# Graph attention on Trainium2: one product for both parts of the carried sums, and loaded comparison matrices in the second layer

## What was changed

In the first layer the high part of the carried sums is copied for partitions 96 to 127 only, and the low part goes to partitions 64 to 95 of the same tile; `prev_col` holds the previous destination in row 95 as well as in row 127, so that `carry` has two rows that can hold ones and one product takes both parts. In the second layer the comparison matrices are loaded from `ends_dram` in place of the row of destinations, and the comparisons on VectorE are gone. The copies of the carried sums in the second layer and in `gine` are cut to partitions 96 to 127.

```diff
@@ -335,7 +335,9 @@
                 sp.wait_ge(prev_set[0], 1)
                 sp.dma_start(k.prev_col[P - 1:P, 1:T], k.dst_dram[0:T - 1, P - 1:P].rearrange("t a -> a t"))\
                     .then_inc(prev_in[0], 16)
-                sp.wait_ge(prev_in[0], 16)
+                sp.dma_start(k.prev_col[P - 33:P - 32, 1:T], k.dst_dram[0:T - 1, P - 1:P].rearrange("t a -> a t"))\
+                    .then_inc(prev_in[0], 16)
+                sp.wait_ge(prev_in[0], 32)
 
                 sp.wait_ge(last_set[0], 1)
                 sp.dma_start(w1n[P - 1:P, 1, :], z_bias[:, :]).then_inc(last_in[0], 16)
@@ -721,7 +723,8 @@
         dst_row = ring("dst_row", [P, P])
         ends = ring("ends", [P, 2, P], F32R)
         msg, y, expd = (ring(n, [P, HC]) for n in ("msg", "y", "expd"))
-        msg_hi, msg_lo, sums_hi, sums_lo = (ring(n, [P, HC], F32R) for n in ("msg_hi", "msg_lo", "sums_hi", "sums_lo"))
+        msg_hi, msg_lo, sums = (ring(n, [P, HC], F32R) for n in ("msg_hi", "msg_lo", "sums"))
+        hi_rows, lo_rows = slice(P - 32, P), slice(P - 64, P - 32)
         et_hi, et_lo = (ring(n, [P, MC, P], F32R) for n in ("et_hi", "et_lo"))
         fix = ring("fix", [P, D])
         src_ps, dst_ps, turn_ps, w2_ps = k.psum[0:4]
@@ -807,8 +810,7 @@
                     pe.wait_ge(zero_set[0], 1)
                 if item.follows(1):
                     pe.wait_ge(sum_lo_set.at(item - 1), sum_lo_set.count(item - 1))
-                pe.matmul(to, ends[s][:, 1, :], sums_hi[(s + PER - 1) % PER][:, :], start=False, stop=False)
-                pe.matmul(to, ends[s][:, 1, :], sums_lo[(s + PER - 1) % PER][:, :], start=False, stop=True)\
+                pe.matmul(to, ends[s][:, 1, :], sums[(s + PER - 1) % PER][:, :], start=False, stop=True)\
                     .then_inc(sum_ps.at(item), 1)
 
             def turn(item):
@@ -855,8 +857,10 @@
 
             def hi_of_sums(item):
                 s = item.slot(PER)
+                if not item.follows(1):
+                    act.wait_ge(zero_set[0], 1)
                 act.wait_ge(sum_ps.at(item), sum_ps.count(item))
-                act.activation(sums_hi[s][:, :], sum_bank[item.slot(2)][:, :], ACT.Copy)\
+                act.activation(sums[s][hi_rows, :], sum_bank[item.slot(2)][hi_rows, :], ACT.Copy)\
                     .then_inc(sum_hi_set.at(item), 1)
 
             def exp_of(item):
@@ -922,8 +926,8 @@
 
         @block.vector
         def _(dve):
-            for t in (sums_hi, sums_lo):
-                last = dve.memset(t[PER - 1][:, :].bitcast(F32), 0.0)
+            for t in sums:
+                last = dve.memset(t[:, :].bitcast(F32), 0.0)
             last.then_inc(zero_set[0], 1)
 
             def segments(item):
@@ -954,7 +958,8 @@
             def lo_of_sums(item):
                 s = item.slot(PER)
                 dve.wait_ge(sum_hi_set.at(item), sum_hi_set.count(item))
-                dve.tensor_tensor(sums_lo[s][:, :], sum_bank[item.slot(2)][:, :], sums_hi[s][:, :].bitcast(F32), ALU.subtract)\
+                dve.tensor_tensor(sums[s][lo_rows, :], sum_bank[item.slot(2)][hi_rows, :],
+                                  sums[s][hi_rows, :].bitcast(F32), ALU.subtract)\
                     .then_inc(sum_lo_set.at(item), 1)
 
             def whole(item):
@@ -1687,7 +1692,7 @@
     TPER = 2 * PER
     ctx, sb, sem = phase(nc, "gat2_messages")
     with ctx:
-        rows_in, same_set, msg_set = sem("rows_in", PER), sem("same_set"), sem("msg_set")
+        rows_in, msg_set = sem("rows_in", PER), sem("msg_set")
         sum_ps, sum_set, zero_set = sem("sum_ps"), sem("sum_set"), sem("zero_set")
         own_set, y_set, sums_set, ve_set, rstd_set, shift_set = (
             sem("own_set"), sem("y_set"), sem("sums_set"), sem("ve_set"), sem("rstd_set"), sem("shift_set"))
@@ -1696,8 +1701,8 @@
         def ring(name, slots, shape, dt=F32):
             return [sb(f"{name}{s}", shape, dt) for s in range(slots)]
 
-        x_own, fix, dst_row = (ring(n, PER, [P, 2, w]) for n, w in (("x_own", D), ("fix", D), ("dst_row", P)))
-        same, carry = (ring(n, TPER, [P, P]) for n in ("same", "carry"))
+        x_own, fix = (ring(n, PER, [P, 2, D]) for n in ("x_own", "fix"))
+        ends = ring("ends", PER, [P, 2, 2, P])
         msg = ring("msg", 3, [P, D])
         sums = ring("sums", 2, [P, D])
         stats, ve, rstd, shift = (ring(n, PER, [P, w]) for n, w in (("stats", 6), ("ve", 2), ("rstd", 2), ("shift", 2)))
@@ -1710,12 +1715,12 @@
                 s = item.slot(PER)
                 two = bass.ds(tile(item, 0).index(), 2)
                 x_rows, fix_rows = (of[two, :, :].rearrange("t p d -> p t d") for of in (k.x_own_dram, k.fix_dram))
-                nodes = k.dst_dram[two, :].rearrange("(a t) e -> a (t e)", a=1).broadcast_to([P, 2 * P])
+                ends_rows = k.ends_dram[two, :, :].rearrange("t p n -> p t n")
                 if item.follows(PER):
                     sp.wait_ge(y_set.at(tile(item - PER, 1)), y_set.count(tile(item - PER, 1)))
                 sp.dma_start(x_own[s][:, :, :], x_rows).then_inc(rows_in.at(item), 16)
                 sp.dma_start(fix[s][:, :, :], fix_rows).then_inc(rows_in.at(item), 16)
-                sp.dma_start(dst_row[s][:, :, :].rearrange("p t e -> p (t e)"), nodes).then_inc(rows_in.at(item), 16)
+                sp.dma_start(ends[s][:, :, :, :].rearrange("p t n e -> p t (n e)"), ends_rows).then_inc(rows_in.at(item), 16)
 
             each_item(sp, T // 2, PER, (0, load))
 
@@ -1743,12 +1748,18 @@
 
         @block.tensor
         def _(pe):
+            def pair(item):
+                return Item(item.i, item.c // 2, PER)
+
+            def ends_of(item):
+                return ends[pair(item).slot(PER)][:, item.c % 2, :, :]
+
             def sum_up(item):
                 pe.wait_ge(msg_set.at(item), msg_set.count(item))
-                pe.wait_ge(same_set.at(item), same_set.count(item))
+                pe.wait_ge(rows_in.at(pair(item)), rows_in.count(pair(item), 48))
                 if item.follows(3):
                     pe.wait_ge(y_set.at(item - 3), y_set.count(item - 3))
-                pe.matmul(sum_bank[item.slot(3)][:, 0:D], same[item.slot(TPER)][:, :], msg[item.slot(3)][:, :],
+                pe.matmul(sum_bank[item.slot(3)][:, 0:D], ends_of(item)[:, 0, :], msg[item.slot(3)][:, :],
                           start=True, stop=False)
 
             def sum_before(item):
@@ -1756,7 +1767,7 @@
                     pe.wait_ge(zero_set[0], 1)
                 if item.follows(1):
                     pe.wait_ge(sum_set.at(item - 1), sum_set.count(item - 1))
-                pe.matmul(sum_bank[item.slot(3)][:, 0:D], carry[item.slot(TPER)][:, :],
+                pe.matmul(sum_bank[item.slot(3)][:, 0:D], ends_of(item)[:, 1, :],
                           sums[(item.slot(2) + 1) % 2][:, :], start=False, stop=True)\
                     .then_inc(sum_ps.at(item), 1)
 
@@ -1775,8 +1786,10 @@
             def copy_sums(j):
                 def stage(item):
                     t = tile(item, j)
+                    if not item.follows(1):
+                        act.wait_ge(zero_set[0], 1)
                     act.wait_ge(sum_ps.at(t), sum_ps.count(t))
-                    act.activation(sums[t.slot(2)][:, :], sum_bank[t.slot(3)][:, 0:D], ACT.Copy)\
+                    act.activation(sums[t.slot(2)][P - 32:P, :], sum_bank[t.slot(3)][P - 32:P, 0:D], ACT.Copy)\
                         .then_inc(sum_set.at(t), 1)
                 return stage
 
@@ -1793,20 +1806,12 @@
 
         @block.vector
         def _(dve):
+            dve.memset(sums[0][:, :], 0.0)
             dve.memset(sums[1][:, :], 0.0).then_inc(zero_set[0], 1)
 
-            def segments(item):
+            def own(item):
                 s = item.slot(PER)
                 dve.wait_ge(rows_in.at(item), rows_in.count(item, 48))
-                for j in range(2):
-                    t = tile(item, j)
-                    if t.follows(TPER):
-                        dve.wait_ge(sum_ps.at(t - TPER), sum_ps.count(t - TPER))
-                    same_and_carry(dve, t, k, dst_row[s][:, j, :], same[t.slot(TPER)][:, :], carry[t.slot(TPER)][:, :])\
-                        .then_inc(same_set.at(t), 1)
-
-            def own(item):
-                s = item.slot(PER)
                 for j in range(2):
                     t = tile(item, j)
                     dve.scalar_tensor_tensor(x_own[s][:, j, :], fix[s][:, j, :], k.ps2[:, bass.ds(t.index(), 1)],
@@ -1845,7 +1850,7 @@
                 dve.scalar_tensor_tensor(shift[s][:, :], stats[s][:, 1:6:3], -1.0, rstd[s][:, :], ALU.mult, ALU.mult)\
                     .then_inc(shift_set.at(item), 1)
 
-            each_item(dve, T // 2, PER, (0, segments), (2, variance), (0, own), (1, make_y(0)), (1, make_y(1)), (2, shift_of),
+            each_item(dve, T // 2, PER, (2, variance), (0, own), (1, make_y(0)), (1, make_y(1)), (2, shift_of),
                       (1, y_sums))
 
 
```

## The computation

```python
def _gat_conv(x, edge_index, W, att_src, att_dst, bias, heads, out_ch, concat):
    ...
    p = jnp.exp(e - m[dst])
    denom = jax.ops.segment_sum(p, dst, num_segments=n)
    alpha = p / denom[dst]
    out = jax.ops.segment_sum(h[src] * alpha[..., None], dst, num_segments=n)
    out = out.reshape(n, heads * out_ch) if concat else out.mean(axis=1)
    return out + bias

h = (x - mu) / jnp.sqrt(var + LN_EPS) * ln_w + ln_b
h = jax.nn.elu(_gat_conv(h, edge_index, W1, att_src1, att_dst1, b1, H1, C1, True))
h = _gat_conv(h, edge_index, W2, att_src2, att_dst2, b2, 1, D, False)
x = _layernorm(x + h)
...
msg = jax.nn.relu(x[src] + edge_attr)
z = x + jax.ops.segment_sum(msg, dst, num_segments=N)
x = _layernorm(x + _layernorm(x + relu(relu(z @ W1 + b1) @ W2 + b2)))
```

## Where the time went without the edit

| | before |
|---|---|
| time, median of 3 runs | 3695.89 us (3695.43 to 3709.24) |
| profiled execution, its own time | 3676.64 us |
| span of the profile | 3674.9 us |
| PE / PEld busy | 3117.1 us (85%) / 2629.3 us (72%) |
| DVE / ACT / POOL busy | 2900.6 us (79%) / 2246.3 us (61%) / 2408.6 us (66%) |
| PE busy, 2340 to 2930 us (first layer, rows with an edge) | 573.41 of 590 us |
| PE / DVE / POOL busy, 3105 to 3300 us (second layer) | 125.87 / 157.23 / 136.21 of 195 us |
| DMA share and rate, 3105 to 3300 us | 0.68, 215 GB/s |

### One profiled run, no edit

One profiled execution on the slowest core, in us unless ns is written; L12 is line 12 of the kernel. 1 busy time (PEld: TensorE's weight loads), 2 busy tenths in 40 slices (PEclk: granted clock), 3 DMA queues, 4 the chain that ended last, 5 costly groups with the idle time before them and its releaser, 6 DMA issues. The chain is left out here.

```text
span 3674.9 us, 67244 instructions
## 1 busy us (share of the span) xinstructions
PE 3117.1 (85%) x18439; PEld 2629.3 (72%) x18439; DVE 2900.6 (79%) x5977; ACT 2246.3 (61%) x4514; POOL 2408.6 (66%) x2429
## 2 busy tenths in 40 slices
PE   0899999999999999999999994499999801667986
PEld 0688888888888888888888884388888700336775
DVE  3588888888888888888888886788888655876887
ACT  0677777777777777777777773255555400664554
POOL 0577776767767677767777772266666573776886
PEclk8899999999999999999999997699999955998999
DMA  2333333333333333333433332134443332764443
GB/s 56 105 121 125 129 133 127 121 123 131 131 128 121 124 132 130 128 121 124 138 130 121 124 125 75 51 115 117 119 122 119 101 96 78 222 208 136 147 151 99
DMA packets 280905, 450.15 MB, mean 122 GB/s; under 512 B 34568, under 2 KB 195899, under 8 KB 280712
## 3 DMA queue, kind: packets, MB, share of 16 engines
q1 hardware_dynamic: 247882, 366.78, 29.8%
q0 software_dynamic: 32928, 82.38, 7.4%
HBM read 198.58 MB, written 258.02 MB: 124 GB/s over the span
## 5 line engine op out<-in xcount | busy, mean ns | idle before, releaser
L1381 POOL TENSOR_TENSOR dense_elu_lo<-dense_elu,dense_elu_hi 128x512 fp32r<-128x512 f32 x392 | 528.6, 1356 | 262.0 <-ACT dense_elu_hi L1314 261.5
L1200 PE MATMUL bank<-w_part,dense_elu_hi 128*128 128x256 f32 x1568 | 441.9, 282 | 0.0
L1201 PE MATMUL bank<-w_part,dense_elu_lo 128*128 128x256 f32 x1568 | 439.9, 281 | 0.0
L1199 PE MATMUL bank<-w_part,dense_elu_hi 128*128 128x256 f32 x1568 | 439.5, 280 | 0.0
L1371 POOL TENSOR_TENSOR dense_ve_rstd_shift<-dense_ve_rstd_shift,minus_half 128x4 f32<-128x4 f32 x392 | 399.3, 1019 | 32.7
L1164 PE MATMUL bank<-dense_xt_hi,w1n_part 128*128 128x512 f32 x784 | 320.6, 409 | 5.4 <-DVE dense_xt_lo L1455 5.0
L1166 PE MATMUL bank<-dense_xt_hi,w1n_part 128*128 128x512 f32 x784 | 312.1, 398 | 0.0
L1165 PE MATMUL bank<-dense_xt_lo,w1n_part 128*128 128x512 f32 x784 | 311.2, 397 | 0.0
L1314 ACT ACTIVATE dense_elu_hi<-dense_elu 128x512 fp32r<-128x512 f32 x392 | 244.4, 624 | 95.7 <-DVE dense_elu L1475 95.7
L1200 PEld LDWEIGHTS bank<-w_part,dense_elu_hi 128*128 128x128 f32 x1568 | 294.7, 188 | 8.8
L1201 PEld LDWEIGHTS bank<-w_part,dense_elu_lo 128*128 128x128 f32 x1568 | 296.5, 189 | 0.0
(11 more groups left out here) (325 smaller groups left out, 10606.8 us busy)
## 6 DMA issues: line engine op xcount, KB each, us to landing
dense_x<-in_x SPq DMA_DIRECT2D x97, 512.0 KB
h_dram<-dense_h SPq DMA_DIRECT2D x97, 512.0 KB, 4.2
x_dram<-dense_y SPq DMA_DIRECT2D x97, 512.0 KB, 3.3
out<-dense_v SPq DMA_DIRECT2D x97, 512.0 KB, 2.7
ht_dram<-dense_ends_t SPq DMA_DIRECT2D x98, 256.0 KB, 2.0
gat_messages_ht<-ht_dram SPq DMA_DIRECT2D x98, 256.0 KB
x_own_dram<-dense_edge_ends SPq DMA_DIRECT2D x98, 128.0 KB, 2.8
ends_dram<-gat_messages_ends SPq DMA_DIRECT2D x98, 128.0 KB, 1.7
```

The costliest lines, as they stand in the source:

```text
L1199: pe.matmul(part, hi[:, m, 2 * q + r, :], w[0][:, m, 0:D], start=False, stop=False)
L1200: pe.matmul(part, hi[:, m, 2 * q + r, :], w[1][:, m, 0:D], start=False, stop=False)
L1201: last = pe.matmul(part, lo[:, m, 2 * q + r, :], w[0][:, m, 0:D], start=False, stop=(r == 1 and m == chunks - 1))
L1381: pool.tensor_tensor(elu_lo[s][:, m, :, 0:p], elu[s][:, m, :, 0:p], elu_hi[s][:, m, :, 0:p].bitcast(F32), ALU.subtract)\
```

## Timing with the edit

The kernel now needs 0.53% less time.

| | before | after |
|---|---|---|
| time, median of 12 runs | 3703.76 us (3684.77 to 3712.84) | 3680.57 us (3675.76 to 3692.72) |
| ratio after to before | | 0.9947 (95% interval 0.9931 to 0.9963) |
| first layer, first to last start of L782 / L785 | 563.7 us | 565.1 us |
| second layer, first message to last scatter (start) | 200.5 us | 190.0 us |

By the ratio the change is worth 19.6 us of 3696 us, faster, at about six tenths of the forecast 32 us; by the medians of these runs it is 23 us. The length of the first layer's stage is taken from the first to the last start of one group of products that runs through it (L782 before, L785 after), and that of the second layer's from its first message to its last scatter.

The account below looks back on a forecast made before the run. TensorE was taken to pace the first layer, and a loop through the load spanning two pairs the second. 3696 - 20 (first layer) - 12 (second layer) = 3664 us, range 3648 to 3684; faster by over 0.5% given 0.81.

Parts of the forecast that it names:

- forecast 32 us: Whole kernel: 20 us less from the first layer and 12 us less from the second, 3696 to 3664 us.
- that TensorE sets the pace of the first layer: First layer's message stage, some 570 us: one product fewer in 98 tiles, 98 x 0.23 = 22.5 us, counted as 20.
- TensorE's 14.0 us of idle time: First layer: TensorE's whole idle time before its 392 products of L782, taken as sign that it sets the pace.
- the freed product hidden behind another wait: First layer: product's saving lost; with the second layer's longer load costing 23 us, 3719 us; slower given 0.04.
- Taking the comparisons from VectorE: Second layer: both comparisons gone, worth at most 31 us, 9 us if load time grows with bytes; counted as 12.
- the load's growth: Second layer: third transfer doubles from 128 to 256 KB per pair, lengthening the 4.74 us load by about 0.9 us.
- the work taken off VectorE: Second layer: both comparisons, 29.9 + 31.2 = 61.1 us in all, or 1.25 us a pair.
- a loop that the forecast took to span two of them: Second layer: load, comparison, own rows and sums release the next load; spans two pairs, so per-pair savings are halved.
- The copy and the subtraction of the sums: First layer: they keep 512 elements per partition, so ScalarE's and VectorE's times there stay unchanged.

## Afterwards

### Why the prediction was right about the second layer and wrong about the first

**The main cause of the measured outcome.** The kernel became 0.53% faster (ratio 0.9947, 0.9931 to 0.9963, some 20 us), and all of it that can be measured came from the second layer's loaded matrices: alone they gave 14.8 us (ratio 0.9960, 0.9940 to 0.9980; 10 us by the medians of the runs), and the merged product of the first layer alone gave nothing (1.0003, 0.9988 to 1.0017). The first layer gained nothing since it did not run at TensorE's pace: a loop held it at 5.7 us a tile, and the freed product became idle time on TensorE. The loop goes from the load of a tile's row of destinations through VectorE's comparisons, own rows and ELU, then through ScalarE's exponential and copies to the store of a result, behind which the load of the next tile but one stands in SyncE's queue. With the two stores of that queue put one step later, so that the load no longer stood behind the newest result, VectorE's wait for the load fell from 88.5 to 2.1 us and the changed kernel's stage from 565.1 to 548.5 us.

**The step that failed: that TensorE sets the pace of the first layer, so that 98 products of 0.23 us come off its time.** The prediction counted 20 us for it, and the first layer's stage went from 563.7 to 565.1 us. It read TensorE's 14.0 us of idle time as proof that nothing else held the stage. The 0.23 us are right: with the stores one step later and GpSimd's two subtractions cut to 16 columns the product was worth 21.9 us. What was missing is that three limits lay within 7% of each other (each stage from one profile; two profiles of the same stage differed by up to 4.6 us):

| first layer's stage, us | two products | one product | worth of the product |
|---|---|---|---|
| stores as they were | 563.7 | 565.1 | none |
| stores one step later | 552.2 | 548.5 | 3.7, within that spread |
| and GpSimd's subtractions cut to 16 columns | 551.0 | 529.1 | 21.9 |

The load's loop stood at about 564 us, VectorE's work at about 548 in the changed kernel (stretched while GpSimd works), TensorE's at 551 with the product and 529 without. Taking work from the one that is not the longest gave nothing here, however full it looked. Of the 14.0 us of idle time 7.9 was one wait at the stage's start, so only some 6 us lay between the tiles, and still the stage took 12 us more than with the stores later. The prediction had named the freed product hidden behind another wait as the way to the other side, but priced it as the unlikely case.

**What the profile of before had shown and the prediction passed over.** In the first layer VectorE stood idle 95.8 us in all before a tile's first comparison, waiting for its row of destinations, in a stage in which it was otherwise busy (2340 to 2950 us, before):
```profile
L695 DVE TENSOR_SCALAR gat_messages_ends<-gat_messages_dst_row,dst_col 128x128 fp32r<-128x128 f32 x98 | 28.4, 290 | 96.0 <-DMA gat_messages_dst_row<-dst_dram 95.8
```

The window of the stage before (length, then busy us and instructions of PE, PEld, DVE, ACT, POOL; clock, DMA share, GB/s) and the same after:
```profile
2349.00:2913.00 564.00, 557.94 (x3131) 476.62 (x3132) 464.31 (x768) 313.72 (x663) 360.42 (x286) 1.00 0.40 117
```

```profile
2363.00:2929.00 566.00, 543.16 (x3037) 460.15 (x3038) 465.10 (x769) 326.91 (x663) 363.05 (x286) 1.00 0.40 116
```

VectorE's 464 us of work and some 93 us of wait for one transfer make up 557 of 564 us; an engine without other slack that waits for a load again and again may stand in a loop with that load, and here it did. TensorE's 558 of 564 us, 99%, looked like a limit, but a product is drawn 0.39 us long and the next starts 0.23 us after it, so short gaps between products are covered. With the stores later and the two products kept, where the stage is at TensorE's pace, it was busy 552.2 of 553 us, one percent more.

The Trainium skill, in "Perfetto Trace Analysis", section "Identifying the Most-Contended Engine", says that the busy share of matmuls is not a good measure of how close TensorE is to its limit, and names two others instead, one of them the busy share of the weight loads. By that rule, the trace agrees: the weight loads stood at 476.6 of 564 us before (84.5%) and 460.2 of 566 after (81.3%), and at 476.0 of 553 (86.1%) with the stores later and two products, and 457.5 of 530 us (86.3%) with one product, the stores later and GpSimd's subtractions cut, where TensorE was busy throughout.

**The second layer: right in direction and size, from two terms that were both too large.** Taking the comparisons from VectorE was forecast at 12 us, from at most 31 us less what the larger load would give back. The stage fell from 200.5 to 190.0 us; with the comparisons put back into the changed kernel it took 201.2 us, and with the matrices loaded in the kernel before 186.1. Over all profiles it took 186 to 190 us in four kernels that load the matrices, and 200 to 202 us in four that compute them. The load's rate rose with it:
```profile
3105.00:3306.00 201.00, 125.87 (x392) 65.11 (x392) 157.39 (x540) 124.35 (x294) 141.09 (x147) 0.92 0.67 211
```

```profile
3121.00:3312.00 191.00, 121.08 (x392) 64.18 (x392) 126.35 (x345) 134.87 (x294) 137.20 (x147) 0.95 0.79 256
```

The first line is before, the second after: VectorE's busy time fell by 31 us, not by the 61 us of the comparisons' rows, since the four comparisons of a pair start 0.2 to 0.3 us apart and their drawn durations overlap; DMA's share rose from 0.67 to 0.79. VectorE waits for the loaded matrices 0.8 us a pair, where it had waited 0.6 us for the row of destinations; whether the transfer sets the pace of this stage no run tests. Of the forecast's terms the load's growth was sized too large (0.9 us for a measured 0.24 us, from the start of a pair's load to its first use in one pair of each kernel) and so was the work taken off VectorE (1.25 us a pair for 31 / 49 = 0.6 us). The two errors nearly cancel: for 49 pairs in a loop that the forecast took to span two of them, the measured terms give 49 x (0.63 - 0.24) / 2 = 10 us. That the size came out is in part luck.

**The rest.** The copy and the subtraction of the sums on 32 partitions in place of 128 were forecast to keep their times, and took 592 ns for 589 on ScalarE and 696 for 679 on VectorE. The last layer, from the last scatter of the second layer to the last of the kernel, took 358.1 us before and 359.1 after. The median after, 3680.6 us, lies in the forecast range of 3648 to 3684 us, but that says little for the forecast: of its 32 us the 20 of the first layer did not come. The second layer's stage shows 10 to 16 us, the timed ratio 13.7 to 25.5; whether something beyond the second layer gave a few us more, the intervals leave open.

### What to carry to other kernels

A full TensorE is no proof that it sets the pace: look for an engine beside it that has no slack other than one steady wait, and follow that wait until it closes into a loop; here its length per tile was the stage's. In a queue that works in order, a load behind the store of the newest result starts only when the newest result is there: one step of lag on the store was worth 11 to 17 us of this stage, and 10 us of the time of the kernel before (ratio 0.9973, 0.9961 to 0.9985). Before counting a saving on one engine, work out what the next engine needs for the same tile; only the difference can be gained.

### What the runs showed of the hardware

In the changed kernel with the two stores one step later, VectorE's ELU, both of whose inputs lie in SBUF, took from 692 to 2367 ns, while the subtraction with one input in PSUM stayed at 695 to 698 ns in the same stage. Durations in ns, min/median/max, there:
```profile
L975 DVE SCALAR_TENSOR_TENSOR gat_messages_y<-gat_messages_expd,gat_messages_y x98: 692/695/2367, 2384.9 to 2928.2; 128x512 f32<-128x512 f32 x98
```

```profile
L961 DVE TENSOR_TENSOR gat_messages_sums<-bank,gat_messages_sums x98: 695/696/698, 2380.7 to 2925.2; 32x512 fp32r<-32x512 f32 x98
```

The timeline of that stage shows what the long ones share: they run beside a subtraction of GpSimd.
```profile
2702.56 2.20 DVE L975 SCALAR_TENSOR_TENSOR gat_messages_y<-gat_messages_expd,gat_messages_y 128x512 f32<-128x512 f32 x1
...
2702.89 1.31 POOL L904 TENSOR_TENSOR gat_messages_ht_lo<-gat_messages_ht,gat_messages_ht_hi 128x512 fp32r<-128x512 f32 x1
...
2708.42 0.69 DVE L975 SCALAR_TENSOR_TENSOR gat_messages_y<-gat_messages_expd,gat_messages_y 128x512 f32<-128x512 f32 x1
```

Of the 98 ELUs 49 overlap such a subtraction and take 2.08 us in the mean; the 49 others take 0.69 us each. Of the subtractions from PSUM 51 overlap one, and they take 0.70 us as the others do. With GpSimd's subtractions cut to 16 columns the ELU's mean fell from 1384 to 695 ns and the second comparison's from 748 to 280. The Trainium skill, in "SBUF — State Buffer", section "Who interferes with whom", says that a VectorE instruction with two SBUF inputs contends with a GpSimd instruction that reads SBUF, and one with a single SBUF input outside certain modes does not. The trace agrees for the ELU and for the subtraction from PSUM. The comparison, with one tensor and a column of scalars from SBUF, is stretched as well; in which mode it ran no run shows. How much stretch there is depends on the schedule: with the stores later VectorE's busy time rose from 465 to 533 us in the changed kernel and fell from 464 to 451 us in the kernel before.
